# Two 16-wide attentions: another order of the TensorE products within a step

### Which function is being tuned?

```python
# layer 0 (causal_attention): q from the projection, k and v quantized
scores = jnp.einsum('bhqd,bhkd->bhqk', q, k) / math.sqrt(HEAD_DIM)
scores = jnp.where(causal, scores, -jnp.inf)
# ... softmax over k, product with v, projection

# layer 1 (paired_attention)
attn = jax.nn.softmax(jnp.einsum('bhsd,bhtd->bhst', q, k) * scale, axis=-1)
attn = attn + rel_bias[None]
out = jnp.einsum('bhst,bhtd->bhsd', attn, v)
```

### What does the change do?

In both attentions the four score products of a step now stand as two pairs. In the causal attention the products for maxima of a step stood behind x = 0 and x = 1, and now both stand between the pairs. In the paired attention they stood behind x = 0, and now stand between the pairs; the product with V, which was divided into two halves of 256 columns (but for the first step of a half of queries), is one of 512 columns behind the second pair. The rows stand between the pairs, behind the products for maxima. The bank order, and ScalarE's order in the causal attention, follow.

```diff
 # causal_attention
     for s in range(NG * ns):
         for x in range(4):
-            if x == 1 and event(rows_at, s):
+            if x == 2 and event(rows_at, s):
                 order.append(("rows", 2 * event(rows_at, s)[0] + event(rows_at, s)[1]))
-            if x == 3 and event(outputs_at, s):
-                order.append(("outputs", 2 * event(outputs_at, s)[0] + event(outputs_at, s)[1]))
             order.append(("scores", 4 * s + x))
+        if event(outputs_at, s):
+            order.append(("outputs", 2 * event(outputs_at, s)[0] + event(outputs_at, s)[1]))
...
-                    cut = [lo + (hi - lo + 2) // 3, lo + 2 * (hi - lo + 1) // 3]
+                    cut = lo + 2 * (hi - lo + 1) // 3
                     scores(s, 0)
-                    maxima(lo, cut[0])
+                    scores(s, 1)
+                    maxima(lo, cut)
                     if event(rows_at, s):
                         rows(*event(rows_at, s))
-                    scores(s, 1)
-                    maxima(cut[0], cut[1])
                     scores(s, 2)
+                    scores(s, 3)
                     if s:
                         values(s - 1)
                     if event(outputs_at, s):
                         outputs(*event(outputs_at, s))
-                    scores(s, 3)
-                    maxima(cut[1], hi)
+                    maxima(cut, hi)
...
-                        if x == 1 and event(rows_at, s):
+                        if x == 2 and event(rows_at, s):
                             rows(*event(rows_at, s))
 # paired_attention
-            if x == 3 and event(rows_at, s):
+            if x == 2 and event(rows_at, s):
                 order.append(("rows", 2 * event(rows_at, s)[0] + event(rows_at, s)[1]))
...
-                def values(s, part):
+                def values(s):
...
-                    cols = slice(0, N) if whole else slice(part * N // 2, (part + 1) * N // 2)
                     for u in range(2):
                         for j in range(2):
                             r = 32 * (2 * u + j)
-                            last = pe.matmul(OP[r:r + 32, cols], Vs[:, g % 2, u, a + j, :], Pr[:, s % 2, u, j, cols],
+                            last = pe.matmul(OP[r:r + 32, :], Vs[:, g % 2, u, a + j, :], Pr[:, s % 2, u, j, :],
                                              start=a == 0, stop=n == last_of[qh], skip_group_check=True)
...
                     scores(s, 0)
+                    scores(s, 1)
                     maxima(lo, hi)
-                    scores(s, 1)
-                    if s:
-                        values(s - 1, 0)
-                    scores(s, 2)
-                    if s:
-                        values(s - 1, 1)
                     if event(rows_at, s):
                         rows(*event(rows_at, s))
+                    scores(s, 2)
                     scores(s, 3)
+                    if s:
+                        values(s - 1)
                     if event(outputs_at, s):
                         outputs(*event(outputs_at, s))
```

More of the change, by code:

```diff
@@ L1111, in scores @@
                               Qs[0:used[u], g % slots, u, qh * N:(qh + 1) * N], start=True, stop=True).then_inc(st_ready, 1)
-                def values(s, part):
+                def values(s):
                     g, n = divmod(s, ns)
                     qh, a = steps[n]
[L1116 to L1124, removed]
-                    cols = slice(0, N) if whole else slice(part * N // 2, (part + 1) * N // 2)
+                    if n == 0:
+                        pe.wait_ge(v_ready, 2 * g + 2)
+                    if a == 0 and 2 * g + qh:
+                        pe.wait_ge(ot_done, 2 * g + qh)
+                    pe.wait_ge(exp_done, 4 * s + 4)
                     for u in range(2):
@@ L1128, in values @@
                             r = 32 * (2 * u + j)
-                            last = pe.matmul(OP[r:r + 32, cols], Vs[:, g % 2, u, a + j, :], Pr[:, s % 2, u, j, cols],
+                            last = pe.matmul(OP[r:r + 32, :], Vs[:, g % 2, u, a + j, :], Pr[:, s % 2, u, j, :],
                                              start=a == 0, stop=n == last_of[qh], skip_group_check=True)
-                    if part == 1:
-                        last.then_inc(pv_done, 1)
+                    last.then_inc(pv_done, 1)
                 def outputs(g, half):
@@ L1152, in _ @@
                     scores(s, 0)
+                    scores(s, 1)
                     maxima(lo, hi)
-                    scores(s, 1)
-                    if s:
-                        values(s - 1, 0)
-                    scores(s, 2)
-                    if s:
-                        values(s - 1, 1)
                     if event(rows_at, s):
                         rows(*event(rows_at, s))
+                    scores(s, 2)
                     scores(s, 3)
+                    if s:
+                        values(s - 1)
                     if event(outputs_at, s):
                         outputs(*event(outputs_at, s))
-                for part in range(2):
-                    values(NG * ns - 1, part)
+                values(NG * ns - 1)
                 outputs(NG - 1, 1)
```

### Where does the old version spend its time?

One profiled execution on the slowest core, in us unless ns is written; L12 is line 12 of the kernel. 1 busy time (PEld: TensorE's weight loads), 2 busy tenths in 40 slices (PEclk: granted clock), 3 DMA queues, 4 the chain that ended last, 5 costly groups with the idle time before them and its releaser, 6 DMA issues. The chain is left out here.

```text
span 2604.6 us, 39133 instructions
## 1 busy us (share of the span) xinstructions
PE 1972.7 (76%) x14401; PEld 1017.3 (39%) x14401; DVE 1599.8 (61%) x3003; ACT 1042.6 (40%) x1890; POOL 769.2 (30%) x987
## 2 busy tenths in 40 slices
PE   6688888887479987899999834887376792479991
PEld 3343435225222244223333312443142461268981
DVE  3777744685358864788888447995584207265442
ACT  3367763343014443677777622222320312144330
POOL 3123320352224432676474202332000000522225
PEclk9799988898779988899999966777698896599995
DMA  5100001000100003000000141000111100452113
GB/s 185 61 25 26 26 8 31 1 1 2 35 0 1 1 13 131 31 27 34 30 31 33 48 135 56 2 2 2 41 62 36 67 0 5 137 175 97 50 46 105
DMA packets 79900, 117.12 MB, mean 45 GB/s; under 512 B 17815, under 2 KB 57763, under 8 KB 78181
## 3 DMA queue, kind: packets, MB, share of 16 engines
q1 hardware_dynamic: 71125, 102.72, 11.6%
q0 software_dynamic: 3664, 9.32, 1.3%
q10 hardware_dynamic: 4928, 2.62, 0.4%
HBM read 80.23 MB, written 34.14 MB: 44 GB/s over the span
## 5 line engine op out<-in xcount | busy, mean ns | idle before, releaser
L1208 DVE TENSOR_REDUCE a_mx<-a_SM 128x2 f32<-128x1024 f32 x256 | 299.7, 1216 | 66.6 <-PE a_SM L1088 66.3
L1191 ACT ACTIVATE a_P<-a_ring 128x512 f32<-128x512 f32 x512 | 289.6, 597 | 107.9 <-PE a_ring L1110 107.3
L907 DVE TENSOR_REDUCE a_mx<-a_SM 128x2 f32<-128x1024 f32 (+1 forms) x192 | 175.9, 951 | 52.4 <-PE a_SM L777 27.9
L893 ACT ACTIVATE a_P<-a_ring 128x512 f32<-128x512 f32 (+3 forms) x384 | 170.9, 504 | 83.7 <-PE a_ring L808 81.7
L1110 PE MATMUL a_ring<-a_Q,a_K 98*128 98x512 bf16 (+1 forms) x512 | 181.1, 392 | 17.8 <-DMA a_Q<-a_MS 15.7
L1129 PE MATMUL a_OP<-a_P,a_V 128*32 128x256 f32 (+1 forms) x1792 | 157.5, 423 | 13.1 <-issue 6.3
L750 POOL TENSOR_SCALAR_AFFINE_SELECT a_P<-a_P 128x128 f32<-128x128 f32 (+1 forms) x256 | 76.4, 306 | 207.3 <-ACT a_P L893 205.6
L3205 POOL CAST work<-work 128x512 bf16<-128x512 f32 x92 | 74.3, 847 | 209.0 <-PE experts_py L3294 194.5
L3374 DVE TENSOR_TENSOR experts_hl<-work 128x512 bf16<-128x512 f32 x92 | 83.8, 968 | 78.8 <-POOL work L3205 78.8
L3278 PE MATMUL experts_ph<-experts_x,experts_w1h 128*128 128x256 bf16 x736 | 127.1, 276 | 3.4 <-DVE experts_x L3368 1.7
L1110 PEld LDWEIGHTS a_ring<-a_Q,a_K 98*128 98x128 bf16 (+1 forms) x512 | 42.9, 102 | 159.6 <-issue 84.0
(11 more groups left out here) (579 smaller groups left out, 4466.4 us busy)
## 6 DMA issues: line engine op xcount, KB each, us to landing
work<-L_ffn_W SPq DMA_DIRECT2D x16, 1024.0 KB, 6.6
conv_tab<-dft_tables SPq DMA_DIRECT2D x8, 1024.0 KB, 4.9
bias_hankel<-bias_rows SPq DMA_DIRECT2D x16, 448.0 KB, 6.1
a_K<-a_k_parts SPq DMA_DIRECT2D x96, 64.0 KB
a_Q<-a_q_parts SPq DMA_DIRECT2D x96, 64.0 KB
expert_rows<-zeros SPq DMA_DIRECT2D x1, 5888.0 KB, 23.0
experts_x<-expert_rows SPq DMA_DIRECT2D x23, 256.0 KB, 3.0
expert_results<-params SPq DMA_DIRECT2D x23, 256.0 KB, 2.2
```

What stands on the lines that cost most here:

```text
L893: act.activation(Pr[:, s % 2, u, j, c0:N], ring[:, bank("scores", 4 * s + x), c0:N], ACT.Exp).then_inc(exp_done, 1)
L907: dve.tensor_reduce(mx[:, g % 2, qt, k0 // N, :], SM[:, c % 2, :, 0:kn], AX.X, ALU.max).then_inc(mx_read, 1)
L1191: act.activation(Pr[:, s % 2, u, j, :], ring[:, bank("scores", 4 * s + x), :], ACT.Exp, scale=scale).then_inc(exp_done, 1)
L1208: dve.tensor_reduce(mx[:, g % 2, qt, k0 // N, :], SM[:, c % 2, :, :], AX.X, ALU.max).then_inc(mx_read, 1)
```

### How fast was the old version?

| what | us |
|---|---|
| time, median of 3 (lowest, highest) | 2604.66 (2601.34, 2606.47) |
| the profiled execution, its span | 2606.15, 2604.6 |
| causal attention, window 93 to 391: busy PE, DVE, ACT | 253.64, 204.93, 195.63 of 298 |
| paired attention, window 1029 to 1484: busy PE, DVE, ACT | 407.05, 350.86, 321.35 of 455 |
| PE's waits, 110 to 390: for ACT's copy of `OP`; for a bank that DVE empties (`L931`) | 14.2; 8.0 |
| PE's waits, 1060 to 1460: for DMA of the rows; for `SM` buffers; for ACT's copy of `OP` | 10.5; 7.1; 5.0 |

### What was predicted before the run?

TensorE was taken to bound both attentions; 33 us gained in paired steps, less 14 for the early rows, plus 4 in the causal attention, made 23 us off 2604.7: about 2582 us, between 2562 and 2602.

### What happened to the run time?

About level: a run takes 0.37% less time than it did.

| | before | changed |
|---|---|---|
| time, median of 8 (lowest, highest), us | 2606.61 (2601.34, 2610.97) | 2595.16 (2590.67, 2604.60) |
| profiled span, us | 2604.6 | 2598.4 |
| causal attention, first score product to last product, us | 109.4 to 390.7: 281.3 | 108.3 to 375.1: 266.8 |
| paired attention, the same, us | 1051.7 to 1483.9: 432.2 | 1036.1 to 1475.8: 439.7 |

The ratio is 0.9963 (0.9947 to 0.9979), so about 10 us came off, where 23 were forecast. The two stages went against the forecast both ways: the causal attention gave 14.5 us and the paired one lost 7.5. Each stage is read from one profiled execution. Other traces agree: with the old order the causal attention took 281.3, 284.2 and 287.0 us in three kernels, with the new one 262.1 to 266.8 in six; the paired one in the old order took 432.2 and 432.5.

The account below looks back on a forecast made before the run.

Parts of the forecast that it names:

- TensorE bounds the paired attention: Paired attention: TensorE, busy 407 of 455 us, sets the pace, ahead of VectorE with 351 and ScalarE with 321.
- the waits for the copied sums and the maxima's buffers: Paired attention: TensorE's waits later in the step, which half of the about 1 us wait at the early rows only replaces.
- An ordinary step loses 0.35 us, 33 us in 96 steps: Paired attention: second pair and whole product, 0.54 + 0.89 against 2 x (0.32 + 0.57) us, in six of eight steps, 16 groups.
- The early rows wait about 1 us each, net 14 us: Paired attention: products turning the row maxima wait about 1 us for VectorE's chain; half replaces other waits; 32 x 0.45 us lost.
- The causal attention gives 4 us: Causal attention: products already overlap, waits for copied sums (14 us) and a bank (8 us) remain or shift; gain 4 us.
- The strongest way to the other side: Paired rows wait 1.1 us net in all 32 steps (35 us), causal maxima 5 us more: about 2612 us; slower 0.10.

### Why was the prediction wrong?

The kernel became 0.37% faster (ratio 0.9963, 0.9947 to 0.9979), 10 us where 23 were forecast. All of it comes from the causal attention, which fell from 281.3 to 266.8 us; the paired attention, forecast to give 19 us, rose from 432.2 to 439.7. With the causal part alone changed, the kernel took 0.9923 (0.9902 to 0.9945) of the old time.

The main cause of the miss is the paired attention, where two things take the gain, each enough to do so without the other:

1. **A DMA loop sets the groups' pace.** Twelve loads of 64 KB fill one DMA queue for some 16 us, behind the rows of a group's second step; the next group's rows queue behind them, and its scores wait for those. From the first load to the next group's first score product it was 18.9 us before and 18.9 with the rows put back behind the product with V (medians of ten groups), and in the changed kernel five of the ten still waited for it. What TensorE saves in the steps between becomes a wait at the group's start.
2. **The rows are asked for too early.** In the changed kernel TensorE waits 26.6 us in 28 places for VectorE's small cast and subtraction, which GpSimd's work stretches from 0.17 us to up to 1.8.

With the rows put back behind the product with V, and all loads, the paired attention took 443.8 us; with six of the twelve loads left out, and early rows, 426.4; with the rows put back and half the loads, 398.8. The old order with half the loads took 422.5. So the new pairs and the whole product do gain 23.7 us, but only where neither of the two is in the way.

Point by point:

- *TensorE bounds the paired attention.* This is the step that failed. It was read from TensorE's share, busy for 407 of 455 us, and from a count of its work per step. The waits before held the sign: most groups started with a wait for the rows' DMA, from the third group on 7.3 us in 12 places. Here the wait was small because the loop and the engine were about equal: a group took 26.7 us (median of ten), and 26.2 in the old order with half the loads. Then the loop takes nearly all of what the engine saves. The forecast weighed the waits for the copied sums and the maxima's buffers, and neither this wait nor the loop behind it.
- *An ordinary step loses 0.35 us, 33 us in 96 steps.* It lost 0.23 (2.86 to 2.63), which is 22 us. The product with V was priced at 0.89 us from its start to the start of a rows product; ahead of a score pair it takes 1.00 (1202.41 to 1203.41). The 23.7 us measured with half the loads and the rows put back agree with the smaller figure.
- *The early rows wait about 1 us each, net 14 us.* The wait was sized well: 26.6 us in 28 places, and the waits for the sums (12 us) and half of those for the maxima's buffers (7 of 13 us) went, as forecast. What the sum left out is the clock, which fell behind such waits: a score pair took 1.02 us instead of 0.60 behind a wait of 1.87 us, and from the third group on the granted clock was 0.95 where it had been 1.00. With half the loads the early rows cost 27.6 us (426.4 against 398.8), at a clock of 0.96 against 1.00. In the old order of the other products the same early rows cost nothing (431.6 us against 432.2): there TensorE waited 13 us more at the rows and 18 less for sums and buffers, no wait at the rows from the third group on was over 1.5 us, and the clock stayed at 1.00.
- *The causal attention gives 4 us.* It gave 14.5. The forecast took its waits to stay; TensorE's waits in this stage fell from 36.5 to 10.7 us, above all the wait for ScalarE's copy of the sums (14.2 to 0.3) and for the bank that VectorE empties (8.0 to 3.1). A likely reason is that all four score products now stand ahead of the product with V, so that there is work between the steps that had waited; which of the moved calls does it was not tried.
- *The strongest way to the other side*, rows that wait 1.1 us net in all 32 steps, came close in the paired attention, though by a loop and a clock that it did not hold.
- *2582 us, between 2562 and 2602.* That the measured 2595 us lie inside is luck: the causal attention gave 10 us more than forecast, which covers part of the some 26 by which the paired one missed.

Why a faster order made the paired attention slower than before is shown in part. With the rows put back behind the product with V, twelve groups started with a wait of 2.0 to 3.3 us for the DMA, and behind 11 of these waits the clock fell: behind one of 2.60 us the first step took 4.77 us instead of 2.63. That step lies in the loop, since the loads of the next round are issued only after the second step's rows, and so a group took 27.8 us (median of ten) against 26.7 before; the one of the ten that kept its clock took 26.3. In the changed kernel five of the ten groups are held by the loop, and five start late behind the waits at the rows and the lower clock. How the 7.5 us divide between these two stays open.

### What carries over to other kernels?

Before counting an engine's work per step, look for a wait that returns once in each round, however short, and follow it round: if a transfer of fixed length lies in that loop, only the stretch of the engine's work inside the loop counts. Ask how early a product's operand is finished before moving the product ahead, as an in-order engine stands at it with all the work behind. When two causes can each take the gain, undoing one of them shows nothing; here only the two together showed it (398.8 us, against 443.8 and 426.4 for one of them undone).

### What did the runs show of the hardware?

- A cast of 128 x 8 elements from SBUF took 0.17 us undisturbed and up to 1.8 us beside GpSimd's tensor operations of 2 us, and ended when one of them ended (1190.96 and 1190.93 us); with that work left out all 19 from 1200 us on averaged 174 ns. The Trainium skill, "SBUF — State Buffer", section "Who interferes with whom", says that VectorE's two-port modes, which a cast can enter, take a port pair shared with GpSimd under an exclusive lock, so that one blocks the other fully, and that VectorE's operations with two SBUF inputs contend with GpSimd's reads. The trace agrees; the large reductions, which read PSUM, kept their mean of 1218 ns with and without GpSimd's work.
- TensorE's granted clock fell to its lower level (1.2 of 2.4 GHz) behind waits of 1.87, 2.40 and 2.60 us in mid-stage, while behind one of 1.82 us it stayed, and with GpSimd's work left out also behind waits of 2.25 and 2.47; the length of the wait alone did not decide. A step of 2.63 us then took up to 4.77. An idle engine was so paid for twice.
- Two transfers of 2 KB with the rows, issued behind 768 KB of loads on the same queue, moved 7.6 us after the first was issued (1220.17 to 1227.74), and their reader started at 1228.95; with no load ahead such packets moved 1.2 us after the issue. The Trainium skill, "DMA: Bandwidth & Descriptors", section "Queues, rings and completion order", says that descriptors are consumed in ring order on each DMA engine; the trace agrees in that the small transfers' packets moved only with the last of the large ones' (1227.74 to 1228.17). Whether another issuing engine's queue would let the rows pass was not tried.
